# Recommender tower: eight one-hot tables made in blocks of four, a per-sample gram of 32 by 28, and a late group of three tables in a chunk of its own

## The diff under test

- Table 6 is looked up by one-hot for all four tiles (before: for two); 18 tables are gathered, 72 gathers.
- VectorE makes the one-hot columns of three or four blocks with one instruction of two tensor operands: the ids and the row numbers, the latter copied to PSUM once. Before it was one instruction a block, with the row numbers as scalar operand. ScalarE still makes one block of a table of 8 and two of a table of 10.
- XT holds the slots of four neighbouring samples side by side, so that writes to it come in runs of four elements.
- The gram multiplies one sample at a time, 32 stationary columns by 28 moving ones, into the 32 partitions of its side; a tile is done in four quarters, and is copied whole: 8 copies of 32 x 224 on each of the two engines.
- The last tile's gram leaves the last group of three tables out; their pairs (4 moving columns a sample) are made in a step of their own and all stand in the first chunk, so that the other two chunks are multiplied with W1 ahead.
- ScalarE no longer does the last relu and copy alone: VectorE takes those of the last piece. TensorE, ScalarE and VectorE have a list of stages each.

```diff
--- before.py
+++ after.py
@@ -34,70 +34,77 @@
 F = N_TABLES + 1
...
+SLOTS = 34
+ROWS = 32
+FIRST = 6
 COLS = 28
+EARLY_COLS = 24
+REPEATS = {6: [0, 33], 7: [1], 8: [2], 18: [3], 19: [4], 20: [5]}
 CHUNKS = 3
 SOURCES = COLS // 4
 H1, H2 = 512, 256
 PART = 125
 SPREAD = 112
...
+SLOTS_ONEHOT = [7, 8, 18, 19, 20, 21, 22, 23]
+GROUP_SLOTS = [[9, 10, 11], [12, 13, 14], [15, 16, 17], [24, 25, 26], [27, 28, 29], [30, 31, 32]]
+SLOTS_GATHERED = [s for slots in GROUP_SLOTS for s in slots]
+GROUPS = [[SLOTS_GATHERED.index(s) for s in slots] for slots in GROUP_SLOTS]
+LATE = len(GROUPS) - 1
...
+BY_DVE = [len(PIECES) - 1]
+
+
+PE_ORDER = """
+onehot0 dense0 rows0.0 onehot1 rows0.1 rows0.2 onehot2 rows0.3 rows0.4 onehot3 rows0.5 rows1.0 onehot4 rows1.1
+rows1.2 onehot5 rows1.3 onehot6 rows1.4 onehot7 gram0.0 gram0.1 rows1.5 rows2.0 rows2.1 gram0.2 gram0.3 gram1.0
+gram1.1 gram1.2 rows2.2 gram1.3 rows2.3 one0 rows2.4 rows2.5 bias0 hidden0 gram2.0 two0 gram2.1 gram2.2 one1
+gram2.3 hidden1 bias1 rows3.0 rows3.1 two1 rows3.2 bias2 rows3.3 one2 rows3.4 hidden2 gram3.0 gram3.1 two2
+gram3.2 gram3.3 bias3 rows3.5 late0 early3 early4 one3 one4 hidden3 hidden4 two3 two4
+"""
+ACT_ORDER = """
+hi0 make0 hi1 make1 onehot0 dense0 hi2 rows0.0 hi3 make2 onehot1 rows0.1 rows0.2 make3 hi4 rows0.3 onehot2
+rows0.4 make4 rows0.5 hi5 rows1.0 onehot3 rows1.1 hi6 make5 onehot4 hi7 make6 rows1.2 rows1.3 make7 onehot5
+weights0 onehot6 onehot7 weights1 rows1.4 rows1.5 pairs0.0 rows2.0 rows2.1 weights2 weights3 rows2.2 pairs1.0
+rows2.3 relu0 rows2.4 rows2.5 hidden0 relu1 hidden1 pairs2.0 rows3.0 rows3.1 rows3.2 rows3.3 relu2 rows3.4
+hidden2 rows3.5 pairs3.0 pairs3.1 relu3 hidden3
+"""
+DVE_ORDER = """
+make0.0 lo0 make0.1 make1.0 lo1 make1.1 make2.0 dense0 lo2 make2.1 make3.0 lo3 make3.1 make4.0 lo4 make4.1
+make5.0 make5.1 lo5 lo6 make6.0 make6.1 lo7 make7.0 make7.1 weights0 weights1 pairs0.0 weights2 weights3
+parts0.0 pairs1.0 parts1.0 two0 pairs2.0 two1 parts2.0 two2 pairs3.0 parts3.0 pairs3.1 parts3.1 relu4 hidden4
+two3
+"""
+
...
+def blocks_of_act(rows):
+
+    return [rows - 2, rows - 1] if rows > 8 else [rows - 1]
+
+
+def batches_of_dve(rows):
+
+    n = rows - len(blocks_of_act(rows))
+    return [(0, 4), (4, n)]
...
+        row_id_psum = psum[:, 7, H2:H2 + 2 * max_rows].rearrange("p (w r) -> p w r", w=2)
...
         def bank_to_XT(bank):
 
-            if bank == ("onehot", n_onehot):
-                src = featT[:, banks.index(bank) % 2, 0:(TILES - PARTLY_FROM) * P]
-                return (XT[:, PARTLY_FROM:TILES, :, SLOTS_GATHERED[-1]], src.rearrange("d (t p) -> d t p", p=P))
             if bank[0] == "onehot":
                 src = gram[:, bank[1] % 4, :]
-                return XT[:, :, :, SLOTS_ONEHOT[bank[1]]], src.rearrange("d (t p) -> d t p", t=TILES)
+                return XT[:, :, :, SLOTS_ONEHOT[bank[1]], :], src.rearrange("d (t q i) -> d t q i", t=TILES, i=4)
             src = featT[:, banks.index(bank) % 2, :]
             if bank[0] == "dense":
-                return XT[:, :, :, SLOT_DENSE], src.rearrange("d (t p) -> d t p", t=TILES)
+                return XT[:, :, :, SLOT_DENSE, :], src.rearrange("d (t q i) -> d t q i", t=TILES, i=4)
             _, t, g = bank
-            k = len(group(t, g))
+            k = len(GROUPS[g])
             s = SLOTS_GATHERED[GROUPS[g][0]]
-            return (XT[:, t, :, s:s + k].rearrange("d p s -> d s p"),
-                    src[:, 0:k * P].rearrange("d (s p) -> d s p", s=k))
+            return XT[:, t, :, s:s + k, :], src[:, 0:k * P].rearrange("d (s q i) -> d q s i", s=k, i=4)
 
         def repeats_of(bank):
...
+        def pair_block(t, x, i, j):
+
+
+            n = rows_of(j)
+            if x == 1:
+                src = late_gram[32 * i:32 * i + n, :].rearrange("p (q x) -> p x q", x=4)[:, j, :]
+                return Z[32 * j:32 * j + n, t % 2, SOURCES - 1, SIDE * i:SIDE * (i + 1)], src
+            first, sources = gram_bank(t), SOURCES - int(t == LAST)
+            src = psum[32 * i:32 * i + n, first:first + 2, 0:HALF * COLS]
+            src = src.rearrange("p b (q m x) -> p x m b q", m=SOURCES, x=4)[:, j, 0:sources, :, :]
+            dst = Z[32 * j:32 * j + n, t % 2, 0:sources, SIDE * i:SIDE * (i + 1)]
+            return dst.rearrange("p m (b q) -> p m b q", b=2), src
...
+            nc.vector.tensor_copy(row_id_psum, row_id[:, 0:2, :]).then_inc(row_id_copied, 1)
+            dve.wait_ge(row_id_copied, 1)
...
                 elif step == "make":
 
...
-                                                ALU.is_equal).then_inc(onehot_ready, 1)
-                elif step == "out" and a[0] == "dense":
+                    if ring_frees[n]:
+                        dve.wait_ge(onehot_used, ring_frees[n])
+                    shape = [PART, c1 - c0, B]
+                    nc.vector.tensor_tensor(onehot_dve[0:PART, ring_at[n][0]:ring_at[n][1], :],
+                                            onehot_ids[i % 3][0:PART, :].unsqueeze(1).to_broadcast(shape),
+                                            row_id_psum[0:PART, width, c0:c1].unsqueeze(2).to_broadcast(shape),
+                                            ALU.is_equal).then_inc(onehot_ready, 1)
...
-                    whole = samples(Z[:, t % 2, 0:CHUNKS, :], q0, q1)
-                    more = samples(Z[:, t % 2, CHUNKS:2 * CHUNKS, :], q0, q1)
-                    last = samples(Z[:, t % 2, 2 * CHUNKS:SOURCES, :], q0, q1)
-                    high, rest = (samples(x[:, t % 2, :, :], q0, q1) for x in Zp)
+                    whole, more, last = (Z[:, t % 2, m:min(m + CHUNKS, SOURCES), :] for m in range(0, SOURCES, CHUNKS))
+                    first, end = ((0, CHUNKS) if t < LAST else (1, CHUNKS) if x == 0 else (0, 1))
+                    high, rest = (z[:, t % 2, first:end, :] for z in Zp)
 
                     def chosen(c, n):
-                        m = mask[:, c:c + n].unsqueeze(2).unsqueeze(3)
-                        return m.to_broadcast([P, n, 4, q1 - q0])
...
+                        nc.vector.copy_predicated(whole, chosen(0, CHUNKS), more).then_inc(merged, 1)
+                        choices += 1
+                        dve.wait_ge(merged, choices)
+                    if first == 0:
+                        nc.vector.copy_predicated(whole[:, 0:1], chosen(CHUNKS, 1), last).then_inc(merged, 1)
+                        choices += 1
+                        dve.wait_ge(merged, choices)
...
                     last.then_inc(featT_ready, 1)
                 elif step == "gram":
-                    batch, = a
-                    t, s0 = BATCHES[batch]
-                    bank = gram_bank(batch)
-
...
+                    t, x = a
+                    n, q0 = x // 2, QUARTER * x
+                    cols = COLS if t < LAST else EARLY_COLS
+
+                    needed = [("rows", t, g) for g in range(len(GROUPS)) if (t, g) != (LAST, LATE)]
+                    needed = [copied.index(b) for b in copied if b[0] in ("dense", "onehot") or b in needed]
+                    pe.wait_ge(featT_act, max(needed) + 1)
+                    if t >= 2:
+                        pe.wait_ge(pairs_act, pairs_done(t - 2, 0))
+                        pe.wait_ge(pairs_dve, pairs_done(t - 2, 0))
+                    if t == LAST:
+                        pe.wait_ge(late_zeroed, 1)
+                    for q in range(q0, q0 + QUARTER):
+                        for i in range(4):
+                            sample, at = XT[:, t, q, :, i], (q - HALF * n) * COLS
+                            last = nc.tensor.matmul(psum[32 * i:32 * i + 32, gram_bank(t) + n, at:at + cols],
+                                                    sample[:, 0:ROWS], sample[:, FIRST:FIRST + cols],
+                                                    start=True, stop=True)
                     last.then_inc(gram_ready, 1)
-                elif step == "one":
+                elif step == "late":
+
+                    pe.wait_ge(*copied_out(("rows", LAST, LATE)))
+                    pe.wait_ge(h1_ready, LAST)
+                    for q in range(SIDE):
+                        for i in range(4):
+                            sample = XT[:, LAST, q, :, i]
+                            last = nc.tensor.matmul(late_gram[32 * i:32 * i + 32, 4 * q:4 * q + 4],
+                                                    sample[:, 0:ROWS], sample[:, FIRST + EARLY_COLS:SLOTS],
+                                                    start=True, stop=True)
+                    last.then_inc(gram_ready, 1)
+                elif step in ("one", "early"):
                     piece, = a
                     t, first, end = PIECES[piece]
                     cols = slice(first, end)
+                    chunks = range(CHUNKS) if t < LAST else range(1, CHUNKS) if step == "early" else range(1)
                     if t == 0:
                         pe.wait_ge(weights_lo, len(weights))
                         pe.wait_ge(dense_lo, 1)
                     elif t < LAST:
```

(62 more changed lines are left out.)

242 lines of the change are left out of this document (106 added, 136 removed).

## What the kernel has to compute

```python
e = jnp.stack([tbl_0[ids[:, 0]], ..., tbl_25[ids[:, 25]]], axis=1)
combined = jnp.concatenate([dense[:, None, :], e], axis=1)          # 512 x 27 x 128
inter = jnp.einsum('bfd,bgd->bfg', combined, combined)[:, triu_i, triu_j]
z = jnp.concatenate([dense, inter], axis=1)
h = jnp.concatenate([z, dense], axis=1)
h = jnp.maximum(h @ W_top1 + b_top1, 0.0)      # 607 x 512
h = jnp.maximum(h @ W_top2 + b_top2, 0.0)      # 512 x 256
y = h @ W_top3                                 # 256 x 1
```

## The kernel as it stood

| | |
|---|---|
| time, median of 3 runs | 131.99 us (130.25 to 132.01) |
| profiled execution | 130.44 us, span 128.6 us |
| busy | PE 105.4, PE weight load 88.7, VectorE 79.3, ScalarE 88.5, GpSimd 78.1 us |
| gathers | 74, first issue at 2.7 us, last issue at 101.9 us, issue to landing 2.6 us (median) |
| lookups of seven tables | end on TensorE at 49.0 us; first gram at 50.1 us |
| mean granted clock of TensorE | 0.973 of 2.4 GHz |

### One profiled run, no edit

How to read it: one execution, slowest core, us unless ns; L and a number is a source line. 1 busy time by engine, 2 the same in 40 slices (tenths; PEclk the granted TensorE clock), 3 DMA queues, 4 the chain that set the end, 5 groups by cost and what they waited for, 6 DMA issues and landing times. The chain is left out here.

```text
span 128.6 us, 2056 instructions
## 1 busy us (share of the span) xinstructions
PE 105.4 (82%) x618; PEld 88.7 (69%) x618; DVE 79.3 (62%) x232; ACT 88.5 (69%) x210; POOL 78.1 (61%) x78
## 2 busy tenths in 40 slices
PE   6919993959998896966689999759999888896691
PEld 6907872738676585965578899556899668885670
DVE  5178819948969662575389998372047831878502
ACT  3046599999999993699989679835158943973130
POOL 2778777888887787787777878777787800000000
PEclk9995999999999999999999999997799999999999
DMA  1799999998899822121212112122121200000000
GB/s 51 234 259 299 243 354 258 244 223 219 215 239 355 198 55 65 45 61 41 61 48 59 41 41 61 41 61 65 45 61 43 61 20 0 5 0 0 0 0 1
DMA packets 6716, 14.06 MB, mean 109 GB/s; under 512 B 2217, under 2 KB 2986, under 8 KB 6706
## 3 DMA queue, kind: packets, MB, share of 16 engines
q1 hardware_dynamic: 4338, 9.08, 26.9%
q0 software_dynamic: 2368, 4.85, 14.4%
HBM read 13.93 MB, written 0.00 MB: 108 GB/s over the span
## 5 line engine op out<-in xcount | busy, mean ns | idle before, releaser
L418 POOL DMA_INDIRECT rows<-tbl,index x74 | 77.9, 1052 | 24.5 <-issue 21.9
L557 DVE COPY Z<-psum 32x56 f32<-32x56 f32 (+1 forms) x128 | 27.7, 216 | 20.6 <-PE psum L685 16.8
L685 PE MATMUL psum<-XT 128*128 128x112 f32 x256 | 31.3, 276 | 5.2 <-ACT XT L426 4.1
L426 ACT ACTIVATE Z<-psum 32x56 f32<-32x56 f32 (+1 forms) x128 | 26.5, 207 | 12.8 <-PE psum L685 9.9
L426 ACT ACTIVATE XT<-psum 128x512 f32<-128x512 f32 (+2 forms) x34 | 32.5, 1059 | 3.0 <-PE psum L661 2.1
L685 PEld LDWEIGHTS psum<-XT 128*128 128x128 f32 x256 | 29.7, 192 | 7.0 <-ACT XT L426 5.1
L527 DVE TENSOR_SCALAR onehot_dve<-onehot_ids,row_id 125x512 fp32r<-125x512 int32 (+1 forms) x60 | 24.4, 472 | 3.6 <-DMA onehot_ids<-ids_by_table 3.0
L643 PE MATMUL psum<-onehot_dve,table_hi 125*128 125x512 f32 (+1 forms) x60 | 19.9, 405 | 6.2 <-ACT table_hi L426 6.1
L643 PE MATMUL psum<-onehot_dve,table_lo 125*128 125x512 f32 (+1 forms) x60 | 19.5, 400 | 1.5 <-DVE table_lo L502 1.5
L643 PEld LDWEIGHTS psum<-onehot_dve,table_hi 125*128 125x128 f32 x60 | 10.9, 194 | 9.1 <-ACT table_hi L426 6.9
L643 PEld LDWEIGHTS psum<-onehot_dve,table_lo 125*128 125x128 f32 x60 | 11.6, 201 | 5.4 <-issue 3.5
(11 more groups left out here) (43 smaller groups left out, 83.0 us busy)
## 6 DMA issues: line engine op xcount, KB each, us to landing
tables_raw<-tbl SPq DMA_DIRECT2D x4, 560.0 KB
onehot_ids<-ids_by_table SPq DMA_DIRECT2D x8, 256.0 KB, 8.1
tables_raw<-tbl SPq DMA_DIRECT2D x4, 448.0 KB
rows<-tbl,index POOLq DMA_INDIRECT x74, 2.6
w_raw<-w_pairs SPq DMA_DIRECT2D x1, 768.0 KB, 8.3
w1d<-w_dense SPq DMA_DIRECT2D x1, 512.0 KB, 7.2
w2s<-w SPq DMA_DIRECT2D x1, 512.0 KB
tables_raw<-tbl SPq DMA_DIRECT2D x4, 65.0 KB
```

Of the source, the lines that this page charges most:

```text
L418: pool.indirect_dma_start(rows[:, t % 2, k, :], None, tables[f], bass.IndirectOffsetOnAxis(ap=index[:, t, f:f + 1], axis=0),).then_inc(gat ...
L426: return nc.scalar.activation(dst, src, ACT.Copy)
L557: nc.vector.tensor_copy(*pair_block(batch, i, j)).then_inc(pairs_dve, 1)
L685: last = nc.tensor.matmul(psum[:, bank + q // 4, q % 4 * P:q % 4 * P + 4 * COLS], quad, quad[:, :, 0:COLS], start=True, stop=True)
```

## Expected

Bounds: GpSimd's gathers, TensorE's queue behind the lookups, and the last tile's chain. Gathers landing at about 96 us plus that chain gave a span of 111 to 119, plus 1.8 from span to time: 117.5 us, range 109 to 129.

## Timing with the edit

Faster: a run takes 3.7% less time than it did.

The changed kernel takes 126.81 us (median of 10 runs, 125.39 to 127.41) against 131.89 us (10 runs) for the kernel before: a ratio of 0.963, 95% interval 0.957 to 0.969. It is faster by 3.7%, about 5 us, where 14.5 us had been forecast. The profiled execution took 125.49 us with a span of 123.7 us. Some executions run in a slower state of the chip; the ratios leave them out.

A forecast was written before the change was run, and what follows sets the result against it.

The forecast's parts named there:

- the gathers would set when the last group is taken up: GpSimd's gathers: 72 at 1.27 to 1.30 us land by about 96 us instead of 104.5, and the end follows that landing.
- the gram cost 10 us a tile: Strongest way to the other side: small weight loads hold TensorE, which trails the gathers; about 135 us, slower given 0.09.
- the end of the lookups: VectorE's one-hots of 34 us, 45 with the low parts, from 6 us on: lookups end near 54, 5 us later.
- GpSimd is no longer held up: VectorE's new one-hot instruction, with an operand in PSUM, runs at the slower rate and does not hold GpSimd up.
- the better of the two cases named: Gram on TensorE: 4 to 5 us a tile if neighbouring samples overlap in the array, otherwise 7 to 8.
- the terms named: Behind the last landing: transposes and copy 1.2 us, late gram 4 to 7, pair copies 1.7, merging 0.8, then 6.7.
- the copies: Gram copies on VectorE and ScalarE: from 64 to 16 a tile, 14 us less on each engine in all.
- The direction: Whole kernel: faster by over 2% given 0.84, within 2% 0.07, slower 0.09.

## Looking back

### Why the prediction was right in its direction and wrong in its size

The forecast was 117.5 us, a gain of 14.5; measured were 126.8, a gain of 5.1 (ratio 0.963, interval 0.957 to 0.969).

**The main cause of the outcome.** The kernel ends a fixed chain of TensorE's work after its lookups, and not a fixed time after its gathers. The first gram starts 11.0 us later (61.1 instead of 50.1 us); from there TensorE needs 45.2 us to the last group of gathered rows instead of 55.2, so that it takes this group up at 106.3 us, 1.0 us later than before, though the gathers end 6.4 us earlier. All that is left is the shorter end, 17.4 us from the last group on instead of 23.3: 5.9 - 1.0 = 4.9 us, which is what the spans differ by. Four runs bear the chain out: with the one-hot blocks made one by one, with a step of ScalarE moved, with the slots of a sample side by side in XT, and with half of the gathers left out, the first gram started at 60.6 to 64.8 us, and the last group was taken up 45.1 to 46.0 us later. The one-hot blocks made one by one moved the first gram by 3.6 us and the span by 4.2 us.

**The step that failed: the gathers would set when the last group is taken up.** The forecast took the last landing, about 96 us, as the start of the final chain, and put what TensorE still had to do by then at nothing. The last gather was issued at 95.5 us and landed at about 98, but TensorE took its rows up at 106.3, 10.3 us behind the forecast's start. With the gathers of the last two tiles left out altogether the kernel took 125.3 us (ratio 0.955, 0.942 to 0.967), some 1 us less. TensorE's own list was not summed: lookups to 60.5 us, then 45.2 us of gram, products and transposes, busy for 41.6 of them. The forecast had TensorE trail the gathers only if the gram cost 10 us a tile; it cost 4.7, and TensorE trailed all the same. The trace before gave a sign of it: the last rows had landed at about 104.5 us, and TensorE came to them at 105.3 straight from a product. It did not stand still for them, and all its waits for rows there add up to 1.7 us. Its list and the gathers came out together, so the gathers alone did not set the end even then.

**A term that was too small: the end of the lookups.** Forecast were 54 us, measured 60.5. The work was sized well (34.1 us of one-hots against 34, at 1.1 ns an element), and VectorE's 45 us from 6 us on leave the 3 us to 54 that TensorE did need behind the last block. But the sum let VectorE run without a pause. It waited 4.8 us for TensorE to free blocks of its ring and 1.2 us for ScalarE's high parts, and did 0.7 us of other work between. The longest of these waits, 3.7 us, stands behind the load of the fourth table, for which ScalarE waited 5.3 us at 20 to 25 us. Had the lookups ended at 54, then 0.7 us to the first gram, 45.2 us of list and 17.4 us of end would give 117.3 us of span and 119 us of time. The last group would still be taken up some 4 us behind the forecast's 96; this is a sum, not a run. Moving one of ScalarE's steps ahead of that wait did not bring the lookups forward, as a wait of 2.1 us for gathered rows took its place. So which single wait holds the first half of the lookups stays open.

**Right: GpSimd is no longer held up.** 35 gathers in the first 45 us instead of 31, 1.31 us from issue to issue (46.19 - 2.83 us for 33 of them) instead of 1.45. With one instruction a block again it is 1.53 us, VectorE is quicker, but the kernel takes 130.7 us, nearly as much as before the change, for TensorE waits 7.7 us for rows, 7.1 of them between the lookups. So the form in blocks, with GpSimd unhindered, is worth some 4 us here, by the gathers' pace during the lookups and not by their end. The Trainium skill says in GPSIMD Engine Reference, section Specifications, that GpSimd's way to SBUF is shared with VectorE when VectorE runs in a two-port mode or reads two operands from SBUF. The trace agrees on the operands: with one of them in PSUM most gathers take 0.94 us, and the seven between 3 and 60 us that take longer (1.08 to 1.64 us) all fall beside an instruction of VectorE with two operands in SBUF, such as a low part. No row shows in which mode the one-block form runs.

**Right, in the better of the two cases named: the gram.** 17.5 ns a record, 14.0 us for three tiles or 4.7 us a tile, because neighbouring samples overlap in different columns of the array. With consecutive samples sent to the same columns a record takes 50 ns and the kernel 167.5 us. The Trainium skill, TensorEngine Tiling (Array Packing), section Theoretical Speedup, gives up to 4 times for a dimension of 32 or less; the trace shows 50 / 17.5 = 2.9 times.

**Right in size, not in its parts: the end.** From the last group to the end it is 17.4 us, where the terms named add up to 14.4 to 17.4 (behind a landing at 96 that is a span of 110.4 to 113.4; the 111 to 119 that was stated is wider than its terms). The forecast kept six of the 21 last products in the chain and put 2.5 us of copies and merging ahead of them. In the trace all 21 stand in the chain, 4.57 us: the inputs of the first 15 were ready only at 111.4 us, so they come behind the late gram, and at half the clock (0.21 instead of 0.12 us each) they take 3.9 us, under which the copies and merging hide. A gap of 1.2 us within the late gram was not in the sum either. That the sizes meet is in part luck.

**Half right: the copies.** The whole-tile copies save each engine some 14 us of busy time (VectorE 13.8 instead of 27.7 us, ScalarE 12.3 instead of 26.5), but copying in quarters again costs only 3 us (ratio 0.987). The new layout of XT halves ScalarE's copies to it (1.21 to 0.60 us) and is worth nothing in time (ratio 0.959 without it, 0.963 with it): TensorE's gram, late part included, is busy for 22.7 us with it and for 17.1 without.

**The direction.** The kernel became faster by the shorter end and not by the earlier end of the gathers, from which the forecast had over half of its gain. So the right direction rests on one of its two reasons.

**Open.** Taking 5.5 us of products from TensorE gained 1 to 2 us, taking the late gathers some 1 us, both together 2.5 us: behind the lookups TensorE's list, ScalarE's list and the clock follow each other so closely that no single one pays in full. That an earlier end of the lookups would be passed on in full was not run; only a later one was. How the 5.9 us of the shorter end divide between the late step of three tables, the shorter gram and the larger copies was not separated either.

### What to carry to other kernels

When an engine's list runs in order and is busy for nine tenths of a stretch, work out when it gets to the last input, not only when the input lands: start of the list plus the sum of its items, against the landing. In the profile before, look whether the engine stood still for that input at all. Products of 32 stationary columns paid here only because neighbouring ones go to different columns of the array; the order of two loops decided over some 41 us. A slower instruction can be the better one if it leaves another engine's path to memory free, and what an access pattern saves where data is written has to be set against what it costs where it is read.

### What the runs showed of the hardware

- Reads of weights and columns with a step of 16 bytes cost TensorE more than adjacent ones: 128 records took 2.24 us with the step and 1.70 us without, 17.5 and 13.3 ns a record.
- Behind 61 us the changed kernel's TensorE stands still three times in the middle of a gram (1.23, 0.75 and 1.22 us), where the profile shows nothing that it waits for. Its 1640 products go with 0.21 MB of instruction traffic, where 618 went with 0.08 MB. With the gram's loops swapped, the same 1640 products at 50 ns a record showed no such gap within a gram. That the gaps come from the traffic was not tried.
- TensorE's clock was at 0.89 of full speed on average during the first part of the late gram with its four columns a product (107.4 to 111 us), and at half through the gap in it and for 18 of the next products. In the kernel before, the clock was at 1.00 during the products of the same layer (120.1 to 122.9 us).
- In the two runs that left 5.5 us of products out, the mean granted clock from the first gram to the last group was 0.92; in the changed kernel it was 1.00. Less work on TensorE did not go with a higher clock here.
- ScalarE's write of single elements 128 bytes apart took 1.12 us for 512 elements, runs of four took 0.60 us.
